# Scaling expert results by their shares out of PSUM and adding them into the output with a scattering DMA

## The diff under test

The two shares of each pair are written to a small DRAM table once known, and for each slot tile a third indirect DMA gathers its 128 shares. VectorE multiplies by the share while it takes the result from PSUM. `out` is filled with x beforehand by eight transfers, and each tile's results are scattered into `out` with an adding DMA, where empty slots are out of bounds and dropped. Each scatter waits for the one before it. The read back, the blend and the final stores are gone. SyncE's program has the new transfers ahead of the loads for expert 1.

```diff
-    results = nc.dram_tensor("results", (1 + TOP * TOK, D), F32).ap()
+    share_rows = nc.dram_tensor("share_rows", (TOP * TOK, 1), F32).ap()
...
@@ SyncE
             for i in range(NT - 2, NT):
                 normed_row(i)
+            for i in range(NT):
+                residual_row(i)      # wait l2_done; resid[:, i, :] -> out, then_inc(rows_kept, 16)
+            sp.wait_ge(share_made, 1)
+            sp.dma_start(share_rows.rearrange("(p n) a -> p (n a)", p=P), share[:, :, :].rearrange("p k i -> p (k i)")
+                         ).then_inc(share_kept, 16)
             with sp.Fori(1, EXPERTS) as e:
                 for n in range(4):
                     sp.wait_ge(piece_lo[n], e * PIECE_PARTS[n])
                     piece(e, n)
-
-
-            sp.wait_ge(all_results, 1)
-            for n in range(2):
-                sp.wait_ge(piece_lo[n], EXPERTS * PIECE_PARTS[n])
-            for i in range(NT):
-                first = 1 + TOP * P * i
-                sp.dma_start(back[i], results[first:first + TOP * P, :].rearrange("(p k) d -> p k d", k=TOP)
-                             ).then_inc(back_in[i], 16)
-            for i in range(NT):
-                sp.wait_ge(blended, TOP * i + TOP)
-                sp.dma_start(out[P * i:P * i + P, :], resid[:, i, :]).then_inc(stored, 16)
-            sp.wait_ge(stored, 16 * NT)
@@ GpSimd
+            def share_slots(t, par):
+                if t >= 2:
+                    pool.wait_ge(y_out, t - 1)
+                nc.gpsimd.indirect_dma_start(
+                    out=slot_share[par][:, :], out_offset=None, in_=share_rows[:, :],
+                    in_offset=bass.IndirectOffsetOnAxis(ap=share_of[:, t:t + 1], axis=0)).then_inc(share_in[par], 16)
+
             def result(t, par):
                 pool.wait_ge(y_out, t + 1)
+                if t >= 1:
+                    pool.wait_ge(y_stored, 16 * t)
                 nc.gpsimd.indirect_dma_start(
-                    out=results[:, :], out_offset=bass.IndirectOffsetOnAxis(ap=result_of[:, t:t + 1], axis=0),
-                    in_=y_sb[par][:, :], in_offset=None).then_inc(y_stored, 16)
+                    out=out[:, :], out_offset=bass.IndirectOffsetOnAxis(ap=added_to[:, t:t + 1], axis=0),
+                    in_=y_sb[par][:, :], in_offset=None, bounds_check=TOK - 1, oob_is_err=False,
+                    compute_op=ALU.add).then_inc(y_stored, 16)
...
                 tokens(t + 1, 1 - t % 2)
+                if t == 0:
+                    pool.wait_ge(places_made, 1)
+                    pool.wait_ge(share_kept, 16)
+                    pool.wait_ge(rows_kept, 16 * NT)
+                share_slots(t, t % 2)
                 if t >= 1:
                     result(t - 1, 1 - t % 2)
@@ VectorE
             link(nc.vector.tensor_copy(token_of[:, :], swap[0][:, 0:SLOT_TILES + 1]))
-            nc.vector.tensor_copy(result_of[:, :], swap[0][:, SLOT_TILES + 1:2 * SLOT_TILES + 2]).then_inc(routed, 1)
+            link(nc.vector.tensor_copy(token_f[:, :], swap[0][:, 0:SLOT_TILES + 1]))
+            nc.vector.tensor_copy(result_f[:, :], swap[0][:, SLOT_TILES + 1:2 * SLOT_TILES + 2]).then_inc(routed, 1)

             dve.wait_ge(share_exp, 1)
             link(nc.vector.tensor_scalar(share[:, 0, :], share[:, 1, :], 1.0, None, ALU.add))
             link(nc.vector.reciprocal(share[:, 0, :], share[:, 0, :]))
-            link(nc.vector.tensor_tensor(share[:, 1, :], share[:, 1, :], share[:, 0, :], ALU.mult))
+            nc.vector.tensor_tensor(share[:, 1, :], share[:, 1, :], share[:, 0, :], ALU.mult).then_inc(share_made, 1)
+            dve.wait_ge(routed, 1)
+            link(nc.vector.tensor_scalar(unused[:, :], result_f[:, :], 0.0, float(TOP * TOK), ALU.is_equal, ALU.mult))
+            link(nc.vector.tensor_scalar(share_of[:, :], result_f[:, :], -1.0, 0.0, ALU.add, ALU.max))
+            nc.vector.tensor_tensor(added_to[:, :], unused[:, :], token_f[:, :], ALU.add).then_inc(places_made, 1)
...
-                nc.vector.tensor_copy(y_sb[par][:, :], y_ps[:, :]).then_inc(y_out, 1)
+                dve.wait_ge(share_in[par], (t + 2 - par) * 8)
+                nc.vector.tensor_scalar(y_sb[par][:, :], y_ps[:, :], slot_share[par][:, :], None, ALU.mult).then_inc(y_out, 1)
...
-            for i in range(NT):
-                dve.wait_ge(back_in[i], 16)
-                for k in range(TOP):
-                    if TOP * i + k:
-                        dve.wait_ge(blended, TOP * i + k)
-                    nc.vector.scalar_tensor_tensor(resid[:, i, :], back[i][:, k, :], share[:, k, i:i + 1], resid[:, i, :],
-                                                   ALU.mult, ALU.add).then_inc(blended, 1)
```

More of the change, by code:

```diff
@@ L76, in program @@
         stats3, meanvar3, rstd3 = sb("stats3", [P, 2, 6], F32), sb("meanvar3", [P, 2, 2], F32), sb("rstd3", [P, 2], F32)
-        token_of, result_of = sb("token_of", [P, SLOT_TILES + 1], U32), sb("result_of", [P, SLOT_TILES + 1], U32)
+        token_of, share_of, added_to = (sb(n, [P, SLOT_TILES + 1], U32) for n in ("token_of", "share_of", "added_to"))
+        token_f, result_f, unused = (sb(n, [P, SLOT_TILES + 1], F32) for n in ("token_f", "result_f", "unused"))
+        slot_share = [sb(f"slot_share{n}", [P, 1], F32) for n in range(2)]
         share = sb("share", [P, TOP, NT], F32)
@@ L191, in program @@
             y_sb = [sc(f"y_sb{n}", [P, D], F32) for n in range(2)]
-            back = [w_raw[i // C][:, i % C // 2, i % 2 * TOP:i % 2 * TOP + TOP, :] for i in range(NT)]
             w_gu_hi, w_gu_lo, w_down_hi, w_down_lo = w_part_hi[0:2], w_part_lo[0:2], w_part_hi[2:4], w_part_lo[2:4]
@@ L213, in program @@
         x3t_mm, x3t_out, lg_mm, lg_out = (sem(n) for n in ("x3t_mm", "x3t_out", "lg_mm", "lg_out"))
-        routing, prob_exp, share_exp, count_mm, slots_mm, routed, all_results = (
-            sem(n) for n in ("routing", "prob_exp", "share_exp", "count_mm", "slots_mm", "routed", "all_results"))
+        routing, prob_exp, share_exp, count_mm, slots_mm, routed = (
+            sem(n) for n in ("routing", "prob_exp", "share_exp", "count_mm", "slots_mm", "routed"))
         piece_in = [sem(f"piece_in{n}") for n in range(4)]
@@ L221, in program @@
                              "hidt_lo", "y_out", "y_stored"))
-        back_in, blended = [sem(f"back_in{i}") for i in range(NT)], sem("blended")
+        rows_kept, share_made, share_kept, places_made = (sem(n) for n in ("rows_kept", "share_made", "share_kept", "places_made"))
+        share_in = [sem(f"share_in{n}") for n in range(2)]
         x_in = [sem(f"x_in{half}") for half in range(2)]
@@ L238, in program @@
         at_hi, at_lo, o_mm, o_done = sem("at_hi"), sem("at_lo"), sem("o_mm"), sem("o_done")
-        stored = sem("stored")
         block = stack.enter_context(nc.Block())
@@ L351, in normed_row, with residual_row @@
                 sp.dma_start(normed_rows[P * i:P * i + P, :], xn3[:, i, :]).then_inc(xn3_stored, 16)
+            def residual_row(i):
+                sp.wait_ge(l2_done, i + 1)
+                sp.dma_start(out[P * i:P * i + P, :], resid[:, i, :]).then_inc(rows_kept, 16)
             sp.wait_ge(l2_lo, 3)
@@ L451, in _ @@
             for table, pattern, base, step in ((row_token, [[0, TOP], [P, NT]], 0, 1),
-                                               (row_result, [[1, TOP], [TOP * P, NT]], 1, TOP)):
+                                               (row_result, [[NT, TOP], [1, NT]], 1, TOP * NT)):
                 nc.gpsimd.iota(table[:, :, :], pattern=pattern, base=base, channel_multiplier=step,
@@ L538, in tail @@
                 pool.wait_ge(y_stored, 16 * t + 16)
-                nc.gpsimd.memset(minus_half[:, 0:1], 0.0).then_inc(all_results, 1)
             full = TOP * TOK // P
```

## What the kernel has to compute

```python
def _L0_ffn_ref(x, kernel_router_DE, kernel_gating_EDF, kernel_up_EDF, kernel_down_EFD):
    # TOP_K = 2, E = 8 experts, D = 512, F = 1024; x is (16, 64, 512): 1024 tokens
    probs_BTE = softmax(einsum('BTD,DE->BTE', x, kernel_router_DE))
    weights_BTX, indices_BTX = jax.lax.top_k(probs_BTE, TOP_K)
    norm_weights_BTX = softmax(weights_BTX)                      # the two shares of a token
    full_weights_BTE = sum(one_hot(indices_BTX) * norm_weights_BTX[..., None], axis=2)
    fuse_BTEF = silu(einsum(x, gating)) * einsum(x, up)          # per expert
    down_BTED = einsum('BTEF,EFD->BTED', fuse_BTEF, kernel_down_EFD)
    return einsum('BTED,BTE->BTD', down_BTED, full_weights_BTE)

x = x + _L0_xattn_ref(_layernorm(x), ctx_1024, ctx_1024, mask, ...)
x = x + _L0_attn_ref(_layernorm(x), ...)
x = x + _L0_ffn_ref(_layernorm(x), ...)
return x
```

## Baseline

| what | value |
|---|---|
| time, median of 3 launches | 1186.44 us (1186.21 to 1188.06) |
| the profiled execution | 1188.27 us, span 1186.5 us, mean granted clock 0.944 |
| PE busy | 1069.5 us (90%) |
| DVE busy | 908.9 us (77%) |
| ACT busy | 590.9 us (50%) |
| POOL busy | 176.8 us (15%) |
| slot tiles in the loop (scatters of `y_sb`) | 19 |

### One profiled run, no edit

How to read it: one execution, slowest core, us unless ns; L and a number is a source line. 1 busy time by engine, 2 the same in 40 slices (tenths; PEclk the granted TensorE clock), 3 DMA queues, 4 the chain that set the end, 5 groups by cost and what they waited for, 6 DMA issues and landing times.

```text
span 1186.5 us, 18087 instructions
## 1 busy us (share of the span) xinstructions
PE 1069.5 (90%) x5460; PEld 906.5 (76%) x5461; DVE 908.9 (77%) x1723; ACT 590.9 (50%) x1092; POOL 176.8 (15%) x180
## 2 busy tenths in 40 slices
PE   4899999999999999999977888745999999999991
PEld 3688888888888888888857778634788888888881
DVE  5599899898989989898978998946277765665644
ACT  3577676677767667776544222221144442452420
POOL 2511001111100111110103332331011101101100
PEclk9999999999999999999978888866999999999996
DMA  7100111110011111011022100344055555355106
GB/s 266 45 28 18 45 44 44 44 44 15 29 44 44 44 44 44 5 39 44 1 72 80 71 1 0 126 157 168 19 196 212 179 209 196 112 210 191 36 18 231
DMA packets 19443, 101.39 MB, mean 85 GB/s; under 512 B 3344, under 2 KB 3344, under 8 KB 12240
## 3 DMA queue, kind: packets, MB, share of 16 engines
q1 hardware_dynamic: 16288, 90.74, 21.3%
q0 software_dynamic: 3120, 10.23, 2.6%
HBM read 91.78 MB, written 9.18 MB: 85 GB/s over the span
## 4 chain that ended last, share of the span: by engine, by line
PE 74%; DVE 16%; issue 4%; ACT 3%; DMA 2%; POOL 0%; DVEq 0%; ACTq 0%; SPq 0%; POOLq 0%
PE proj L1264 10%; PE proj L1266 10%; PE proj L1265 10%; PE turn L1369 3%; PE gate L1264 3%; PE gate L1265 3%; PE gate L1266 3%; PE up L1266 3%; PE up L1264 3%; PE up L1265 3%; PE y_ps L1264 3%; PE y_ps L1266 3%; PE y_ps L1265 3%; PE mix L1313 3%; PE score L1359 2%
## 5 line engine op out<-in xcount | busy, mean ns | idle before, releaser
L796 DVE TENSOR_TENSOR w_lo<-w_raw,w_hi 128x2048 fp32r<-128x2048 f32 x46 | 104.0, 2290 | 44.2 <-ACT w_hi L730 38.9
L637 ACT ACTIVATE keys<-proj 64x512 fp32r<-64x512 f32 x128 | 75.9, 593 | 103.5 <-PE proj L1266 101.8
L417 POOL TENSOR_TENSOR qbd_lo<-qT,qbd_hi 32x256 fp32r<-32x256 f32 x64 | 47.9, 748 | 469.2 <-PE score L1360 465.4
L730 ACT ACTIVATE w_hi<-w_raw 128x2048 fp32r<-128x2048 f32 x48 | 90.0, 1910 | 51.1 <-PE y_ps L1266 29.3
L765 ACT ACTIVATE gate_tanh<-gate 128x512 f32<-128x512 f32 x38 | 22.7, 598 | 167.3 <-PE up L1266 167.3
L1264 PE MATMUL proj<-ctx_hi,wk_hi 128*128 128x512 f32 x256 | 101.6, 397 | 1.8 <-issue 0.8
L1264 PE MATMUL proj<-wv_hi,ctx_hi 128*128 128x512 f32 x256 | 102.7, 401 | 0.0
L1265 PE MATMUL proj<-wv_lo,ctx_hi 128*128 128x512 f32 x256 | 100.2, 391 | 0.0
L1266 PE MATMUL proj<-wv_hi,ctx_lo 128*128 128x512 f32 x256 | 100.1, 391 | 0.0
L1265 PE MATMUL proj<-ctx_lo,wk_hi 128*128 128x512 f32 x256 | 100.0, 391 | 0.0
L1266 PE MATMUL proj<-ctx_hi,wk_lo 128*128 128x512 f32 x256 | 99.9, 390 | 0.0
(11 more groups left out here) (256 smaller groups left out, 2767.7 us busy)
## 6 DMA issues: line engine op xcount, KB each, us to landing
w_raw<-in_gate_up SPq DMA_DIRECT2D x16, 2048.0 KB, 7.8
ctx_raw<-in_ctxT SPq DMA_DIRECT2D x16, 1024.0 KB, 4.8
w_raw<-in_down SPq DMA_DIRECT2D x16, 1024.0 KB, 4.8
mask_raw<-in_mask SPq DMA_DIRECT2D x32, 128.0 KB, 2.6
w_raw<-results SPq DMA_DIRECT2D x8, 512.0 KB, 7.5
resid<-in_x SPq DMA_DIRECT2D x2, 1024.0 KB, 7.7
l_raw<-in_wk SPq DMA_DIRECT2D x2, 1024.0 KB, 6.0
normed_rows<-xn SPq DMA_DIRECT2D x8, 256.0 KB, 6.5
```

The costliest lines, as they stand in the source:

```text
L637: nc.scalar.activation(keys[own, j, half, :], proj[u % 2][own, :], ACT.Copy).then_inc(kv_hi, 1)
L730: nc.scalar.activation(hi, raw, ACT.Copy).then_inc(piece_hi[n], 1)
L796: return nc.vector.tensor_tensor(out_lo, whole, hi.bitcast(F32), ALU.subtract)
```

## Timing with the edit

Change in run time: +0.36%.

The changed kernel takes 1191.13 us (median of 6 launches, 1190.57 to 1192.61), the kernel before 1187.53 us on the same chip. The ratio is 1.0036, with an interval of 1.0025 to 1.0046: slower by 0.36%, where 1169.3 us had been forecast.

What follows compares the result with a forecast made beforehand. TensorE was taken to bound the expert loop. Terms: -20.3 us (end) + 1.5 (slower last scatter) + 0.2 (extra copy) + 1.5 (later first gather) = -17.1 us, so 1169.3 us, range 1165.5 to 1175.0.

Steps and rivals of the forecast that it cites:

- I expect no change inside the loop: Expert loop: TensorE is the bound and GpSimd mostly waits for the next `y_sb`, so the change costs 0 us there.
- The third indirect DMA per tile: Expert loop, GpSimd: one more indirect DMA per tile has room because GpSimd mostly waits; no change in time.
- The rival named in the forecast: Expert loop: adding scatters outlast a tile's 17.7 us, 19 tiles cost 2 us more each, kernel 1207 us; slower given 0.04.
- The front: Before the first tile: one more copy costs 0.2 us; expert 1's 2 MB load beside the first gather costs 1.5 us.
- The end: After the last scatter: 20.3 us of read back, blends and last store go; the adding scatter's 4 to 5 us landing returns 1.5.
- The multiply by the share: Expert loop, VectorE: the multiply should cost about what the copy it replaces did.
- the fill of `out` with x: Front, during routing: the filling falls into the gap before 793 us and costs nothing.

## Looking back

### Why the prediction was wrong

The forecast was 1169.3 us, 17 us faster; measured were 1191.13 us, 0.36% slower than before. The gain of dropping the read back and the blend was real. It was more than eaten by the gathers of the next tile's rows, which came late in the expert loop and at its front.

- **"I expect no change inside the loop": the step that failed.** The reason given was that GpSimd mostly sits waiting. It does, but its program is in order, and the gather that TensorE needs next stands right behind the scatter. From the first to the last result the loop took 320.7 us instead of 309.1 us, 11.6 us more, 9.6 us of it in six waits of TensorE for gathered rows at expert changes. Putting the gather ahead of the scatter, and nothing else, gave 309.7 us and a time of 1181.5 us. That late gather is the main cause of the measured outcome. The third indirect DMA per tile, the one of the shares, was still there with the gather moved, so it did have room, as forecast.
- **What makes the gather late is a chain of four links.** The constant bound of the adding scatter comes with a register move that carries the wait, so the scatter starts 0.55 us later. It then falls 0.15 us behind VectorE's split of the next expert's weights into a high and a low part, instead of ahead of it, and takes 3.6 us instead of 1.0. The gather behind it starts 3.2 us later, together with a 2 MB weight load, and lands after 10 us instead of 5. The 6.6 us that TensorE had to spare are used up. Three cuts were made alone, each enough to end all six waits: with the bound set once in a register the kernel took 1181.0 us, with the 2 MB load cut to 256 KB 1180.7 us, with the gather moved ahead 1181.5 us. With the addition left out it took 1184.9 us and the six waits stayed, so the addition's longer instruction and landing are the smaller share. The split was never moved by itself; that it holds the scatter is read from the times at which both end.
- **The rival named in the forecast was not what happened.** It was that the adding scatter outlasts a tile's 17.7 us. It lands in 3.7 to 7.0 us.
- **The front: right mechanism, wrong size.** It was forecast that the load of expert 1, moved behind the shares, would share the transfer engines with the first gather and cost 1.5 us. The gather took 9.0 instead of 5.4 us, and the first result came 3.8 us late. With the load put first again the first gather took 3.55 us and the kernel 1184.3 us, so the collision costs the gather 5.4 us where 1.5 us had been put down. It is partly hidden: in the kernel before the first gather's instruction started 0.35 us behind a weight split and took 3.06 us, and with the new small operations on VectorE the split comes just behind it, and it takes 1.25 us.
- **The end: 18.8 us forecast, 11.4 us measured.** The last scatter landed 4.7 us after its start, inside the 4 to 5 us forecast and 0.4 us above the 4.3 us in the sum. Not counted were 1.3 us of branches and the DRAIN of 4.8 us at the end of GpSimd's program. They had been hidden under the blend and are last now, after a wait for the last landing; they make 6.1 of the 7.4 us that are missing. The later start of the scatter is 0.6 us more: with the bound set once the end was 12.0 us long instead of 12.6. That a shorter tail of GpSimd's program gives these back was not tried.
- The multiply by the share cost 751 ns where the copy cost 692 ns, and the fill of `out` with x (issued 783.2 to about 788 us) delayed nothing: both as forecast.

The Trainium skill states in "SBUF — State Buffer", section "Who interferes with whom", that a VectorE instruction with two SBUF inputs contends with a GpSimd instruction that reads SBUF, and that the order of issue decides who is blocked. The trace agrees on GpSimd's side. The split reads two SBUF tiles, the scatter reads its indices there, and 0.15 us behind or 0.41 us ahead of the split makes 3.6 or 1.6 us. On the other side no blocking shows: VectorE's two split operations took 4.49 us together in both orders, so a scatter that had started 0.41 us before did not lengthen them. Whether that scatter was still reading SBUF by then, no run shows.

### What to carry to other kernels

Before adding work to an engine that mostly waits, look at what stands behind it in that engine's program and how much time that has to spare at its worst moment, not on average; put the transfer that someone needs next ahead of the one that nobody waits for. Look in the built program for the instruction that carries the wait: a constant operand can become a register move that takes it over, and half a microsecond can decide who comes first. When the work that hid the last instructions of an engine's program is removed, count the branches and the drain of that engine into the new end.

### What the runs showed of the hardware

- An indirect DMA's instruction on GpSimd that starts while a VectorE operation with two SBUF inputs is under way ended about the same time after that operation, however far behind it started: 0.9 us for a gather that started 0.84 us behind, 0.9 us for an overwriting scatter 0.15 us behind (878.85 against 877.94), 1.5 us for an adding scatter 0.15 us behind (880.17 against 878.67). These are the times that such instructions have without a split, but for 0.1 us (1.0, 1.0 and 1.6 us).
- A scatter that adds usually takes 1.6 us on GpSimd and lands after 4.9 us, one that overwrites the same rows 1.0 us and 2.8 us (medians of 19).
- A gather of 256 KB beside a 2 MB load on SyncE's queue lands after 10.1 us, with the load cut to 256 KB after 5.3 us. The Trainium skill states in "DMA: Bandwidth & Descriptors", section "Queues, rings and completion order", that each transfer engine goes round its queues a packet at a time. By that rule a small transfer is slowed beside a large one rather than kept out, and the trace agrees: in the changed kernel the gather landed at 890.5 us (880.48 + 10.06) and the load at 892.4 us, 11.4 us after its issue at 881.0, where the median of such loads in the kernel before is 7.8 us. So both were slowed, and neither waited until the other was through.
- GpSimd's closing DRAIN took 4.81 us in the changed kernel and in all six variants, and 3.26 us in the kernel before. Why the two differ was not looked into.
